# A two-layer transformer kernel: the order of its stages rewritten in smaller pieces, attention of one batch beside the experts of the other

### What is the reference?

```python
B, N, C, NH, HD, E, HID = 2, 512, 144, 16, 9, 4, 576
def attention(x, shift, scale, gate, w):
    h = ln(x) * (1 + scale) + shift
    q, k, v = split_heads(h @ w.qkv + w.b_qkv)
    o = softmax(q @ k.T * HD ** -0.5) @ v
    return x + gate * (o @ w.proj + w.b_proj)
# layer 0
x = attention(x, ...)
xn = ln(x) * (1 + scale) + shift
cw = softmax_of_top2(xn @ w_gate)                       # weight of each expert, 0 for two of four
hmid = gelu(xn @ w1[e] + b1[e])                         # for each expert e
x = x + g_mlp * sum_e cw[e] * (hmid[e] @ w2[e] + b2[e])
# layer 1
x = attention(x, ...)
x = x + gate_f * (gelu((ln(x) * (1 + scale) + shift) @ w_fc1 + b_fc1) @ w_fc2 + b_fc2)
```

### What does the change do?

The schedule is written anew in smaller stages: a unit is two stages of two blocks (`mx`), a slot two stages of two blocks of scores (`sc`), and the products with V of the slot before (`pv`) stand between them; the transposes of the maxima (`turnmax`), the copy of a group's output (`copy`) and its transpose back (`back`), the loads of ScalarE's tables (`table`) are stages of their own, and second products (`fc2`) are single pieces of one key tile and one expert. Batch 0's first half of the experts stands beside the units 27 to 31 and batch 1's last eight slots; batch 1's attention end stands beside batch 0's second half. In layer 1 three units stand among first products, the next three and five slots take the pieces of `fc2`, six units stand without a slot, and the first batch's `mlp1` stands before the slot 27 and its `mlp2` among the projection of the second. The bias sum of the experts (`ybias`) goes from VectorE to GpSimd, with one `y` per batch; GpSimd does all but four instead of all but six pieces of its weight splitting before its loop. `hTa` and `hSa` get one buffer per batch, and the staging of Q and K of the layer 1 batches goes to `stage1`.

```diff
+    waiting, ended, turned = [], [], set()
+    def turnmax(*pairs):
+        for pair in pairs:
+            if pair not in turned:
+                turned.add(pair)
+                s.append(("turnmax", pair))
+    def unit_end(u):
+        if u and u % 2 == 0:
+            turnmax(u // 2 - 1)
+    def unit(u, between=()):
+        s.append(("mx", u, 0))
+        s.extend(between)
+        s.append(("mx", u, 1))
+        unit_end(u)
+    def pv():
+        if waiting:
+            gn, k = waiting.pop()
+            s.append(("pv", gn, k))
+            if k == NT - 1:
+                ended.append(gn)
+    def copy(vector=False):
+        s.append(("copy", ended[-1], vector))
+    def back():
+        s.append(("back", ended.pop()))
+    def slot(l, j, u=None, first=(), second=()):
+        g, k = j // NT, j % NT
+        s.extend([("mx", u, 0)] if u is not None else [])
+        s.append(("sc", l, g, k, 0))
+        s.extend(first)
+        pv()
+        s.extend([("mx", u, 1)] if u is not None else [])
+        s.append(("sc", l, g, k, 1))
+        s.extend(second)
+        waiting.append((B * HG * l + g, k))
+        if ended and k == 0:
+            copy()
+        elif ended and k == 1:
+            back()
+        if u is not None:
+            unit_end(u)
+    def fc1(b, half, lo, hi):
+        s.extend(("fc1", b, half, c, c + 1) for c in range(lo, hi))
+    def fc2(b, half, k, e):
+        return [("fc2", b, half, k, e)]
     for u in range(UNIT_LEAD):
-        s += [("max", 0, u)] + ([("ada", 1, u)] if u < 3 else [])
-    for l in range(L):
-        n0 = B * l
-        after = {(4, 3): [("osplit", l, 0)], (5, 0): [("turn", l, 0, "a")], (5, 2): [("proj", l, 0), ("ln", l, 2)],
-                 (7, 0): [("turn", l, 0, "b")]}
-        if l == 0:
-            after[7, 1] = [("gate", 0)]
-        else:
-            after[0, 2] = [("turn", l, 1, "a")]
-            after[0, 3] = [("qkv", l, 1, 0, 1)]
-            after[1, 0] = [("qkv", l, 1, 1, 2)]
-            after[1, 1] = [("qkv", l, 1, 2, 3)]
-            after[1, 2] = [("qkv", l, 1, 3, QKV)]
-        for g in range(B * HG):
-            for k in range(NT):
-                s += [("slot", n0, g, k)] + after.get((g, k), [])
-        s += [("tail", n0, 0), ("tail", n0, 1), ("tail", n0, 2), ("osplit", l, 1)]
-        if l == 0:
-            s += [("fc1", 0, 0, 0, CHH), ("turn", 0, 1, "a"), ("ybias", 0), ("fc2", 0, 0, 0, 2), ("proj", 0, 1), ("ln", 0, 3),
-                  ("fc2", 0, 0, 2, NT), ("fc1", 0, 1, 0, CHH), ("turn", 0, 1, "b"), ("fc2", 0, 1, 0, 2),
-                  ("gate", 1), ("fc2", 0, 1, 2, NT)]
-            s += [("ln", 1, 0), ("fc1", 1, 0, 0, CHH - 1), ("turn", 1, 0, "a"), ("ybias", 1), ("fc1", 1, 0, CHH - 1, CHH),
-                  ("qkv", 1, 0, 0, QKV), ("fc2", 1, 0, 0, NT), ("fc1", 1, 1, 0, 5), ("max", B, 0),
-                  ("fc1", 1, 1, 5, 7), ("max", B, 1), ("fc1", 1, 1, 7, CHH)]
-            for j in range(NT):
-                s += [("max", B, 2 + j), ("fc2", 1, 1, j, j + 1)]
-            s += [("ln", 1, 1)]
-        else:
-            s += [("mlp1", 0, 0, 0, 1), ("turn", 1, 1, "a"), ("proj", 1, 1), ("ln", 1, 3), ("mlp1", 0, 0, 1, CH1),
-                  ("mlp2", 0), ("turn", 1, 1, "b"), ("mlp1", 1, 0, 0, CH1), ("mlp2", 1)]
+        unit(u)
+        s.extend([("ada", 1, u)] if u < 3 else [])
+    for j in range(16):
+        slot(0, j, UNIT_LEAD + j)
+    slot(0, 16, 22)
+    slot(0, 17, 23)
+    s += [("osplit", 0, 0), ("turn", 0, 0, "a")]
+    slot(0, 18, 24)
+    s += [("proj", 0, 0), ("ln", 0, 2)]
+    slot(0, 19, 25)
+    slot(0, 20, 26)
+    slot(0, 21)
+    s += [("turn", 0, 0, "b")]
+    slot(0, 22)
+    s += [("gate", 0)]
+    slot(0, 23)
+    s += [("gates", 0), ("table", "gelu"), ("ybias", 0)]
+    fc1(0, 0, 0, 1)
+    for n, u in enumerate(range(27, 31)):
+        s.append(("mx", u, 0))
+        fc1(0, 0, 1 + 2 * n, 2 + 2 * n)
+        s.append(("mx", u, 1))
+        fc1(0, 0, 2 + 2 * n, 3 + 2 * n)
+        unit_end(u)
+    s += [("table", "exp")]
+    pieces = [fc2(0, 0, k, e) for k in range(NT) for e in range(E2)]
+    s += pieces.pop(0)
+    slot(0, 24, 31, pieces.pop(0))
+    turnmax(15)
+    for j in range(25, 31):
+        slot(0, j, None, pieces.pop(0))
+    slot(0, 31)
+    s += [("table", "gelu")]
+    fc1(0, 1, 0, 1)
+    pv()
+    copy()
+    fc1(0, 1, 1, 2)
+    back()
+    fc1(0, 1, 2, 4)
+    s += [("osplit", 0, 1), ("turn", 0, 1, "a")]
+    fc1(0, 1, 4, 6)
+    s += [("proj", 0, 1), ("ln", 0, 3), ("finish",)]
+    fc1(0, 1, 6, 9)
+    s += [("table", "exp")]
+    pieces = [fc2(0, 1, k, e) for k in range(NT) for e in range(E2)]
+    for n in range(3):
+        s += pieces.pop(0)
+    s += [("turn", 0, 1, "b")]
+    for n in range(2):
+        s += pieces.pop(0)
+    s += [("gate", 1), ("gates", 1), ("table", "gelu"), ("ybias", 1)]
+    for n in range(3):
+        s += pieces.pop(0)
+    s += [("heads",), ("ln", 1, 0), ("finish",)]
+    fc1(1, 0, 0, 6)
+    s += [("turn", 1, 0, "a"), ("qkv", 1, 0, 0, 3)]
+    fc1(1, 0, 6, 9)
+    s += [("table", "exp"), ("qkv", 1, 0, 3, QKV)]
+    for k in range(NT):
+        for e in range(E2):
+            s += fc2(1, 0, k, e)
+    s += [("table", "gelu")]
+    fc1(1, 1, 0, 3)
+    for n, u in enumerate(range(32, 35)):
+        s.append(("mx", u, 0))
+        fc1(1, 1, 3 + 2 * n, 4 + 2 * n)
+        s.append(("mx", u, 1))
+        fc1(1, 1, 4 + 2 * n, 5 + 2 * n)
+        unit_end(u)
+    s += [("table", "exp")]
+    pieces = [fc2(1, 1, k, e) for k in range(NT) for e in range(E2)]
+    unit(35, pieces.pop(0))
+    unit(36, pieces.pop(0))
+    unit(37, pieces.pop(0))
+    for j in range(5):
+        slot(1, j, 38 + j, pieces.pop(0))
+    s += [("ln", 1, 1)]
+    slot(1, 5, 43)
+    slot(1, 6, 44)
+    slot(1, 7, 45)
+    slot(1, 8, 46)
+    s += [("turn", 1, 1, "a")]
+    slot(1, 9, 47)
+    turnmax(23)
+    s += [("qkv", 1, 1, 0, 3)]
+    slot(1, 10)
+    s += [("qkv", 1, 1, 3, QKV)]
+    for j in range(11, 16):
+        slot(1, j)
+    pv()
+    copy()
+    back()
+    s += [("osplit", 1, 0)]
+    unit(48)
+    s += [("turn", 1, 0, "a")]
+    unit(49)
+    s += [("proj", 1, 0), ("ln", 1, 2)]
+    for u in range(50, 54):
+        unit(u)
+    for j in range(4):
+        slot(1, 16 + j, 54 + j)
+    s += [("turn", 1, 0, "b")]
+    for j in range(4, 10):
+        slot(1, 16 + j, 54 + j)
+    turnmax(31)
+    slot(1, 26)
+    s += [("table", "gelu"), ("mlp1", 0, 0, 0, CH1), ("table", "exp")]
+    for j in range(27, 31):
+        slot(1, j)
+    slot(1, 31)
+    pv()
+    copy(True)
+    back()
+    s += [("osplit", 1, 1), ("mlp2", 0, 0, 1), ("turn", 1, 1, "a"), ("mlp2", 0, 1, 2), ("proj", 1, 1), ("mlp2", 0, 2, 3),
+          ("ln", 1, 3), ("table", "gelu"), ("mlp2", 0, 3, NT), ("turn", 1, 1, "b"), ("mlp1", 1, 0, 0, CH1),
+          ("mlp2", 1, 0, NT)]
+    assert not waiting and not ended
...
-        hT = {"a": [sb("hTa", [P, N])] * B, "b": [sb(f"hTb{b}", [P, N]) for b in range(B)]}
-        hS = {"a": [sb("hSa", [ROWS, N], BF16)] * B, "b": [sb(f"hSb{b}", [ROWS, N], BF16) for b in range(B)]}
+        hT = {buf: [sb(f"hT{buf}{b}", [P, N]) for b in range(B)] for buf in "ab"}
+        hS = {buf: [sb(f"hS{buf}{b}", [ROWS, N], BF16) for b in range(B)] for buf in "ab"}
...
-        for place in (prob, stage1, prob, big):
+        for place in (prob, stage1, stage1, stage1):
...
-        y = sb("y", [P, NT, C])
+        y2 = [sb(f"y{b}", [P, NT, C]) for b in range(B)]
+        y = y2[0]
+        yterm = sb("yterm", [P, NT, C])
...
-            ahead = len(rest_of) - 6
+            ahead = len(rest_of) - 4
...
+                if stage[0] == "ybias":
+                    b = stage[1]
+                    pool.wait_ge(cw_ready, b + 1)
+                    pool.wait_ge(ld_w[0], 16 * LATE0)
+                    for e in range(E):
+                        row = b2bc[:, e, :].unsqueeze(1).to_broadcast([P, NT, C])
+                        share = cw[b][:, :, e].unsqueeze(2).to_broadcast([P, NT, C])
+                        link(G_.tensor_tensor(yterm[:, :, :] if e else y2[b][:, :, :], row, share, ALU.mult))
+                        if e:
+                            ins = G_.tensor_tensor(y2[b][:, :, :], y2[b][:, :, :], yterm[:, :, :], ALU.add)
+                            if e < E - 1:
+                                link(ins)
+                    ins.then_inc(y_ready, 1)
...
+                elif kind == "heads":
+                    dve.wait_ge(ld_w[1], 16 * LATE1)
+                    dve.wait_ge(w_split, 4)
+                    heads_innermost(1, False)
+                    heads_innermost(1, True)
...
-
+                elif kind == "gates":
+                    b = stage[1]
...
+                    _, b, half, k, e2 = stage
+                    dve.wait_ge(y_ready, b + 1)
+                    if added_before(i):
+                        dve.wait_ge(s_free, S_AT[added_before(i)])
+                    e = E2 * half + e2
+                    bank = take(s_at)
```

(197 more changed lines are left out.)

148 lines of the change are left out of this document (53 added, 95 removed).

### What did one profiled run look like?

One profiled execution on the slowest core, in us unless ns is written; L12 is line 12 of the kernel. 1 busy time (PEld: TensorE's weight loads), 2 busy tenths in 40 slices (PEclk: granted clock), 3 DMA queues, 4 the chain that ended last, 5 costly groups with the idle time before them and its releaser, 6 DMA issues.

```text
span 417.4 us, 6259 instructions
## 1 busy us (share of the span) xinstructions
PE 364.4 (87%) x2051; PEld 155.9 (37%) x2051; DVE 289.9 (69%) x787; ACT 220.7 (53%) x441; POOL 122.3 (29%) x254
## 2 busy tenths in 40 slices
PE   8889898887888788999999988868988888787996
PEld 5444121222213122485865824512232223122555
DVE  7972797897886932637279436698988887942733
ACT  1344137787757785413346041146877777686330
POOL 4409994886766410000000001111122122110000
PEclk9899659999889996999999999979999999999999
DMA  7056956339100000000000560000453000000001
GB/s 212 6 161 156 242 105 146 95 100 309 40 0 4 0 3 0 0 2 2 1 2 0 171 174 4 3 0 0 153 129 68 3 2 0 2 1 0 2 1 58
DMA packets 26474, 24.62 MB, mean 59 GB/s; under 512 B 7765, under 2 KB 21898, under 8 KB 26442
## 3 DMA queue, kind: packets, MB, share of 16 engines
q1 hardware_dynamic: 19418, 21.63, 18.3%
q0 software_dynamic: 4576, 1.73, 2.5%
q10 hardware_dynamic: 2448, 0.85, 0.8%
HBM read 16.10 MB, written 7.94 MB: 58 GB/s over the span
## 4 chain that ended last, share of the span: by engine, by line
PE 59%; DVE 23%; ACT 7%; DMA 3%; issue 3%; POOL 2%; SPq 2%; DVEq 0%; POOLq 0%; ACTq 0%
PE bank L1242 13%; DVE nmax L1029 10%; PE bank L1384 8%; PE bank L1413 7%; PE bank L1368 7%; PE bank L1423 6%; ACT prob L1192 5%; PE bank L1394 3%; PE bank L1446 2%; PE bank L1301 2%; PE bank L1371 2%; DVE hN L775 1%; SPq L500 1%; DVE hN L735 1%; DVE stats L720 1%
## 5 line engine op out<-in xcount | busy, mean ns | idle before, releaser
L1029 DVE TENSOR_REDUCE nmax<-bank 128x1 f32<-128x512 f32 x256 | 162.6, 683 | 35.1 <-PE bank L1413 33.9
L1192 ACT ACTIVATE prob<-bank 128x512 f32<-128x512 f32 x256 | 135.6, 598 | 52.5 <-PE bank L1423 44.5
L1413 PE MATMUL bank<-Ks,Qs 54*128 54x512 bf16 x256 | 80.6, 418 | 31.2 <-DVE nmax L1029 21.2
L1423 PE MATMUL bank<-Qs,Ks 56*128 56x512 bf16 x256 | 69.8, 405 | 6.5 <-ACT prob L1192 5.2
L1242 PE MATMUL bank<-prob,Va 128*32 128x512 f32 x512 | 72.5, 640 | 0.2
L1413 PEld LDWEIGHTS bank<-Ks,Qs 54*128 54x128 bf16 x256 | 18.6, 94 | 112.0 <-DVE nmax L1029 80.8
L1177 ACT ACTIVATE big<-bank 128x512 f32<-128x512 f32 (+1 forms) x46 | 27.5, 597 | 57.6 <-PE bank L1371 57.5
L644 POOL CAST mpart<-nmax 128x8 bf16<-128x8 f32 x24 | 4.6, 193 | 155.5 <-DVE nmax L1029 138.2
L1384 PE MATMUL bank<-w,big 128*128 128x144 f32 (+1 forms) x320 | 43.8, 303 | 0.5 <-DVE nmax L1029 0.4
L650 POOL DMA_DIRECT2D Qs<-mT x48 | 26.9, 562 | 57.3 <-ACT mT L1199 57.3
L1384 PEld LDWEIGHTS bank<-w,big 128*128 128x128 f32 (+1 forms) x320 | 37.5, 189 | 6.1 <-DVE nmax L1029 1.4
(11 more groups left out here) (176 smaller groups left out, 439.0 us busy)
## 6 DMA issues: line engine op xcount, KB each, us to landing
Ks<-qk_parts SPq DMA_DIRECT2D x24, 112.0 KB
Qs<-qk_parts SPq DMA_DIRECT2D x24, 112.0 KB
qk_parts<-prob SPq DMA_DIRECT2D x4, 384.0 KB, 3.0
mod<-modulation SPq DMA_DIRECT2D x5, 288.0 KB, 6.4
w<-in_L_cond_w_dram SPq DMA_DIRECT2D x3, 432.0 KB, 5.8
w<-in_L_cond_w_dram SPq DMA_DIRECT2D x4, 288.0 KB, 3.1
qk_parts<-prob SPq DMA_DIRECT2D x4, 256.0 KB, 2.7
Ks<-qk_parts SPq DMA_DIRECT2D x4, 224.0 KB
```

Of the source, the lines that this page charges most:

```text
L1029: V.tensor_reduce(nmax[:, half, r * NT + k:r * NT + k + 1], bank[:, :], AX.X, ALU.max, negate=True).then_inc(s_free, 1)
L1192: A.activation(probs[:, k % 2, j, :], bank[:, :], ACT.Exp, scale=SCALE).then_inc(t_free, 1)
L1413: M.matmul(bank[:, :], Qs[n % B][rows, c, tile * P:(tile + 1) * P], Ks[n % B][rows, c, :], start=True, stop=True).then_inc(s_full, 1)
L1423: M.matmul(bank[:, :], Ks[b][rows, c_, k * P:(k + 1) * P], Qs[b][rows, c_, :], start=True, stop=True).then_inc(t_full, 1)
```

### What were the times without the change?

| | |
|---|---|
| time, median of 3 runs | 418.19 us (417.71 to 419.2) |
| the profiled execution's own time | 419.17 us |
| its span in the profile | 417.4 us |
| TensorE matmul busy | 364.4 us (87%) |
| VectorE busy | 289.9 us (69%) |
| ScalarE busy | 220.7 us (53%) |
| GpSimd busy | 122.3 us (29%) |
| granted TensorE clock, mean | 0.945 of full speed |

### What did the forecast say?

VectorE was taken to bound the attention slots and TensorE the expert stretch. Savings of 13, 9 and 5 us against 7 us more gave 20 us, less 5 for waits of the strict order: 403 us, range 389 to 417.

### What happened to the run time?

Slower: a run takes 19.5% more time than it did.

The kernel became slower: 500.09 us (median of 4 runs, 496.7 to 503.78) against 418.63 us in the same comparison, a ratio of 1.195 (95% interval 1.186 to 1.204). The profiled execution's span is 497.7 us where it was 417.4 us. Of each kernel's four executions, those at a lower granted clock that took over 1.5% longer than its fastest are left out of the ratios and of the times given for the experiments.

The account below looks back on a forecast made before the run.

Parts of the forecast that it names:

- 13 us saved in layer 0: Layer 0: half of batch 0's experts, about 20 us of TensorE, beside four units and eight slots saves 13 us, stalls included.
- 9 at the start of layer 1: Start of layer 1: six units and five slots share the work with second products, where VectorE idled 2.88 us; 9 us saved.
- 5 at the end: Last 34 us, holding the first batch's MLP: 5 us less, with its first products moved among the slots.
- 5 for all waits of the strict order: Whole kernel: 5 us taken off the summed saving of 20 us for waits of the strict order.
- 7 us more: Layer 1: six units alone without exponentials, and first products with two table loads entering the slots, cost 7 us.
- VectorE bounds the slots: Attention slots: VectorE's four row maxima, 2.73 us, against ScalarE's four exponentials, 2.39 us, make VectorE the bound.
- The way to a slower time that the prediction named: GpSimd's added work holds TensorE at each pair, with banks waiting on two engines: some 30 us, 428 us; slower 0.10.
- The products with V were counted as nothing: Slots: products with V amid the scores cost nothing while VectorE is bound.

### Why was the prediction wrong?

The forecast was 403 us, 15 us less than before: 13 us saved in layer 0, 9 at the start of layer 1 and 5 at the end, against 7 more in layer 1 and 5 for all waits of the strict order. The kernel took 500.09 us.

**The main cause of the slower time is the order in layer 1.** Setting the second batch a chain behind the first leaves 40 us, from 337 to 377 us, in which VectorE takes no row maxima. With layer 1's order put back, and all else of the change kept, the kernel took 457.63 us instead of 500.09: half of the 81 us. With layer 0's order put back as well it took 440.18 us, another 18 us less by the ratios. The remaining 21 us (ratio 1.048) belong to the rest of the change; no run divided them. That kernel's trace shows some 6 us of them: between 85 and 165 us TensorE waits 7.6 us for GpSimd, where it waited 1.5 us before.

**The step that failed is the term "7 us more" for layer 1.** Its 7 us paid for six units without exponentials and for first products with two table loads among the slots. The six slots without maxima before those units, and the wait between, stood in no term but the 5 us for all waits. The sum went stage by stage, as if the next unit could start when its stage was reached. But the unit's data hang on a chain: products for Q and K, VectorE's splits, a DMA to memory, a DMA back. The products end at 342 us. The splits were made steps that go on only beside a row maximum or a second product, and the six slots hold neither, so they start at 362.3 us; the maximum follows at 377.2 us. With the splits run at once the unit started at 362.9 us, and the ratio to the kernel before fell from 1.195 to 1.164, some 13 us. Even then 25 us without maxima were left, because the list puts the next unit behind the six slots and the group's end. From its first maximum to the end layer 1 took 172.2 us before and 224.0 after, and 178.9 with its order put back. In the kernel before, the same chain ran under slots whose units were still six ahead, and the maxima never stopped.

**"VectorE bounds the slots" was true of the kernel before and did not carry over.** Its four maxima, 2.73 us, filled a slot of 2.75 us there. After the change VectorE idles 67 us in front of the maxima where it had idled 35, with nearly the same work in all, 286.0 us against 289.9. Its work had to be continuous to be the bound, and the new order broke it up.

**The 13 us saved in layer 0 did not come.** Slots with a piece of second products were counted at 2.75 us and took 3.9. The piece and the products with V, 1.4 and 1.0 us of TensorE, stand at one place of the slot, and the four blocks of scores behind each other at the other, where three banks let TensorE go on only after an exponential of 0.59 us. With the products with V moved to the slot's end those slots took 3.3 us in the mean. Where nothing else stood in one it took 3.15 us, all of it TensorE's work, so that 2.75 us was too little for the work alone. Layer 0 up to the first maximum of layer 1 got 28.5 us longer instead.

**Of the 9 us for the mixed start of layer 1 seven came.** From the first maximum to the first exponential of layer 1 it is 19.8 us after and 26.9 us before. The gain was lost again in the hole.

**The end did not get 5 us shorter.** From the last exponential to the end it is 35.2 us before and 37.5 after. Before, TensorE worked on the first batch's MLP there (389.5 to 400.4 us) while VectorE did the second batch's layer norm. After, with the first products gone from there, TensorE waits for that layer norm for 6.95 us, until 478.4 us. Moving work out uncovered a wait.

**The way to a slower time that the prediction named was real, with the wrong weight and the wrong place.** It said that GpSimd would hold TensorE at each pair of heads, some 30 us with other stalls, at a chance of 0.10. GpSimd does hold TensorE, but three times in layer 0: 11.4 us of TensorE's waits between 97 and 165 us end with GpSimd's preparation of a pair, since its pieces of weights (until 101 us) and its bias sum (150 to 160 us) stand ahead of it. With nearly all of that work taken away, more than the change had added, the kernel took 477.8 and 480.0 us, 21 us less. The order of both layers is worth 60 us. Up to the first maximum of layer 1 the traces put it the other way: 20.6 of the 28.5 us lost there go with GpSimd's work, 12.7 with the orders put back. The two overlap there, and no run parts them. The chance of 0.10 for slower was too small for a new list that four engines walk in a fixed order and that no trace had shown.

**The products with V were counted as nothing.** In the order of before no cost is seen: the ratio is 1.048 with them amid the scores (1.042 to 1.054) and with them at the end (1.038 to 1.058). In the new order they cost 8 us (1.195 against 1.176). The prediction had its condition right, that they are free while VectorE is bound; in the slots with pieces of second products VectorE was busy 5.8 of 31 us.

**The clock added to it.** TensorE's granted clock has two levels, 2.4 and 1.2 GHz. In the hole TensorE was busy 20 of 40 us, and behind it, from 373 to 411 us, the page's clock row stands at 5 tenths, the lower level; the mean went from 0.945 to 0.869. The products with V of a slot take 1.86 us at 102.85 us, right after TensorE's wait for GpSimd, instead of 0.99. TensorE's busy time is 35 us longer for the same matmuls; how much of that lies on the chain was not tried by itself. Two executions of the kernel with the splits run at once give an idea: 483.8 us at a mean of 0.894 and 490.4 us at 0.864.

The Trainium skill, "Perfetto Trace Analysis", section "Optimization Strategy", says that where the most contended engine changes over time, performance may be improved by interleaving those regimes. In this case the interleaving as a whole lost 81 us, and only its start of layer 1, 7 us, shows the gain.

### What carries over to other kernels?

Before laying one stage beside another, find the engine that bounds the kernel and follow what its next input hangs on; a new order is only as good as the longest stretch in which that engine has nothing ready. Work that advances only beside other work (a step per maximum, per product) stops where the new order has none of it, so it must be run out before such a stretch. A slower engine that does a small step of the critical chain should have no long work in front of that step in its own order.

### What did the runs show of the hardware?

The sum of the bias cost GpSimd 1.15 us for a product and 1.40 us for an addition of 128x576 f32 in the first batch, where VectorE's additions and products of that shape in the kernel before took 0.75 to 0.81 us. The Trainium skill, "GPSIMD Engine Reference", section "Engine selection", puts GpSimd at about half of VectorE's speed for operations with two inputs; the trace agrees, at 1.4 to 1.9 times.

A change of ScalarE's table is a load of 1283 ns. Besides the first, at the start, the changed kernel has eleven of them, 14.1 us in all, and the kernel before five:

```profile
L1182 ACT ACT_TABLE_LOAD x11 | 14.1, 1283 | 0.2
```

TensorE's recorded clock does not always tell its speed. One execution of the kernel with both orders put back and the products with V at the slot's end took 1686.94 us, where others took about 440. In its trace TensorE is busy 1678.0 of 1685.1 us, and one matmul of the products with V takes 2769 ns in the mean, 676 ns in the changed kernel. The granted clock is recorded as 1.0, and VectorE's maxima take 686 ns, as elsewhere. What slowed TensorE is open.
